# Leaving out dummy matmuls from the second unit on: a fused four-layer linear-attention and expert kernel on eight cores

## Chip, cores and metric

The kernel runs on all 8 cores of one Trainium2 chip. The metric is device time in microseconds (us) of the slowest core; lower is better. The cores do not talk to each other, so the slowest one alone sets the time. Cores 0 to 3 are one die, cores 4 to 7 the other.

## What is computed

The input is x, 4 sequences of 512 tokens with 128 features, all in float32. Four blocks follow each other, each with a residual and a layer norm around it: a cumulative key pooling, a sign-weight linear layer, a linear-attention transformer of four layers, and a mixture of eight experts.

```python
x = layernorm(x + pooled_keys(x))           # block 1
x = layernorm(x + sign_linear(x))           # block 2
for l in range(4):                          # block 3, linear attention, 16 heads of 8
    q, k, v = x@Wq[l]+bq[l], x@Wk[l]+bk[l], x@Wv[l]+bv[l]
    att = causal_linear_attention(elu(q)+1, elu(k)+1, v)
    x = ln(x + att@Wo[l] + bo[l])
    x = ln(x + gelu(x@W1[l]+b1[l])@W2[l] + b2[l])
x = layernorm(x_before_block_3 + ln(x))
top_p, top_idx = top_k(softmax(x@gate_w), 128)   # block 4: each expert takes 128 tokens
x = layernorm(x + scattered(top_p * expert(x[top_idx])))
```

## The kernel before

Two cores share a sequence. Both compute blocks 1 to 3 for all 512 tokens, and each computes the experts for its half. The 512 tokens are two groups of 256. Block 3 is a loop over 8 units, a unit being one layer for one group (unit u is layer u // 2, group u % 2), with one more turn for what is left of the last unit. In turn u the engines do the attention of unit u and, woven in between, the feed-forward part of unit u - 1. The order of work on each engine is written out by hand, and engines meet by semaphores alone.

TensorE (PE) goes in this order through a turn: projections of keys, values and queries (L396, L407, L401), five dummies, transposes of the keys (`keys_to_tokens`, L321), transposes of z1 of the unit before (L483), the chunk states (L423), the first feed-forward product (`mlp_up`, L494), half of the scores (L435), the denominators (L442), the second feed-forward product (`mlp_down`, L504), the other half of the scores, the attention with earlier chunks and within the chunk (`attend_before` L455, `attend_within` L465, both of small tiles of 32 rows or columns), one dummy, the transposes of z2 of the unit before (`norm2_to_features`, L513), and the output projection (`output`, L474). The transposes of z2 give, by a copy on ScalarE (ACT, L795), xT, which the next turn's projections read.

ACT's order in a turn: exponential of the keys (k_exp, L745), the two steps of the reciprocal deviation (lv, rs, L667 and L669), exponential of the queries (L749), four copies to v_blk (L764), the copy of the transposed keys (keys_tm, L758), x1T (L753), four copies of the queries (L770), a table load, four gelu (hidden, L775), a table load, the inverted denominators, and xT. VectorE (DVE): the residual sum y (L1059) with its statistics (L888, L891), the biased values (v_tm), the key map (k_min, kT), z1, the query map, sums and spreads, the masked scores, the second residual sum (L1071), z2, and the quotient attT (`divide`, L1053), which waits for `attend_within`.

`keep_clock(n)` issues n matmuls of the identity with itself into a PSUM bank that nobody reads before it is written again. It waits for nothing and nothing waits for it. Besides the calls in the diff there are others (before the loop, in turns 0, 1 and 8), which stay as they are.

Of the kernel before, what the change touches and what calls it, by code (L numbers as in the profile page):

```python
# [38 lines left out]
def build(nc, a, out):  # L39
# [6 lines left out]
    with ctx:  # L46
# [271 lines left out]
        def _(pe):  # L318
# [9 lines left out]
            def keep_clock(n, bank=4):  # L328


                for _ in range(n):
                    pe.matmul(banks[bank][:, 0:128], ident[:, :], ident[:, :], start=True, stop=True)  # L332

            def norm_to_features(n, k):

                pe.wait_ge(d_z, NT * (n + 1))
                return transpose_tiles(part0(n % G, k), (z0, x1, x2)[n // G][:, n % G])
# [21 lines left out]
            def ffn_to_tokens(g):  # L359
                pe.wait_ge(v_cl, g + 1)  # L360
                transpose_tiles(part0(g, 7), ffn0[:, g].rearrange("p (t d) -> p t d", d=128)).then_inc(p_fT, 1)
# [28 lines left out]
            def project_keys(u):  # L390
                if u == 0:
                    pe.wait_ge(ld_a, 48)
                pe.wait_ge(s_xT, u + 1)
                if u:
                    pe.wait_ge(s_ktm, u)
                pe.matmul(k_ps, w_qkv[:, layer(u), 1, :], xT[:, group(u)], start=True, stop=True).then_inc(pe_k, 1)  # L396

            def project_queries(u):
                if u:
                    pe.wait_ge(s_q, u)  # L400
                pe.matmul(q_ps, w_qkv[:, layer(u), 0, :], xT[:, group(u)], start=True, stop=True).then_inc(pe_q, 1)  # L401

            def project_values(u):
                if u:
                    pe.wait_ge(s_att, u)
                for t in range(NT):
                    mm = pe.matmul(v_ps[:, t * 128:(t + 1) * 128], xT[:, group(u), t * 128:(t + 1) * 128],  # L407
                                   w_qkv[:, layer(u), 2, :], start=True, stop=True)
                mm.then_inc(pe_v, 1)

            def keys_to_tokens(u):
                pe.wait_ge(s_k, u + 1)
                transpose_tiles(kT_ps, kT[:, u % 2].rearrange("p (t d) -> p t d", d=128)).then_inc(pe_kT, 1)

            def states(u):

                pe.wait_ge(s_ktm, u + 1)
                pe.wait_ge(s_vb, RT * (u + 1))
                kv_out = kv_ps.rearrange("p (c t r) -> p t r c", t=NT, r=RT)
                for t in range(NT):  # L420
                    for j in range(4):
                        q = slice(32 * j, 32 * j + 32)
                        mm = pe.matmul(kv_out[q, t, :, :], keys_tm[:, u % 2, t, q], v_blk[:, u % 2, t, :, q],  # L423
                                       start=True, stop=True, skip_group_check=True)
                mm.then_inc(pe_kv, 1)

            def scores(u, i):
                pe.wait_ge(s_kg, 3 * (u + 1))
                pe.wait_ge(s_kp, u + 1)
                pe.wait_ge(s_qj, 4 * (u + 1))  # L430
                if u == 0:
                    pe.wait_ge(s_xT, G)
                for k in range(4):
                    n = 4 * i + k
                    mm = pe.matmul(s_ps[i][:, k * 128:(k + 1) * 128], keys_g[:, u % 2, n, :, :],  # L435
                                   queries_j[:, u % 2, n, :, :], start=True, stop=True)
                mm.then_inc(pe_s, 1)

            def denominators(u):
                pe.wait_ge(s_qk, u + 1)  # L440
                pe.wait_ge(s_kv, u + 1)
                pe.matmul(den_ps, same_head[:, :, :].rearrange("p h e -> p (h e)"), qk_sum[:, u % 2], start=True,  # L442
                          stop=True).then_inc(pe_den, 1)
# [34 lines left out]
            def norm1_to_features(u):  # L478
                if u:
                    pe.wait_ge(s_h, NF * u)  # L480
                for t in range(NT):
                    pe.wait_ge(s_z1, NT * u + t + 1)
                    mm = pe.transpose(z1T_ps[:, t * 128:(t + 1) * 128], z1[:, u % 2, t, :], ident[:, :])  # L483
                mm.then_inc(pe_z1T, 1)

            def mlp_up(u, fs):
                if u == 0:
                    pe.wait_ge(ld_1, 16)
                pe.wait_ge(s_x1T, u + 1)
                for f in fs:  # L490
                    if u and f == 0:
                        pe.wait_ge(s_y2, u)
                        pe.wait_ge(s_xT, min(G + u, UNITS))
                    mm = pe.matmul(h_ps[f], w_1[:, layer(u), f * 128:(f + 1) * 128], x1T[:, u % 2],  # L494
                                   start=True, stop=True)
                mm.then_inc(pe_h, 1)

            def mlp_down(u, fs):
                if u == 0 and fs[0] == 0:
                    pe.wait_ge(ld_2, 16)  # L500
                pe.wait_ge(s_h, NF * u + fs[-1] + 1)
                for f in fs:
                    for t in range(NT):
                        mm = pe.matmul(y2_ps[:, t * 128:(t + 1) * 128], hidden[:, u % 2, f, t * 128:(t + 1) * 128],  # L504
                                       w_2[:, layer(u), f, :], start=(f == 0 and t == 0), stop=(f == NF - 1),
                                       skip_group_check=True)
                if fs[-1] == NF - 1:
                    mm.then_inc(pe_y2, 1)

            def norm2_to_features(u):  # L510
                for t in range(NT):
                    pe.wait_ge(s_z2, NT * u + t + 1)
                    mm = pe.transpose(z2T_ps[:, t * 128:(t + 1) * 128], z2[:, u % 2, t, :], ident[:, :])  # L513
                mm.then_inc(pe_z2T, 1)
# [6 lines left out]
            def own_to_features(g):  # L521

                pe.wait_ge(ld_e, 64)
                pe.wait_ge(g_sel, HALVES)
                pe.wait_ge(f_z, NT * (g + 1))
                for h in range(HALVES):
                    mm = pe.matmul(own_ps[g], x3[:, g, h, :], own_ident[:, h, :], start=(h == 0),
                                   stop=(h == HALVES - 1))
                mm.then_inc(pe_own, 1)
# [50 lines left out]
            for u in range(UNITS + 1):  # L580
                if u < UNITS:
                    if u != 1:
                        project_keys(u)
                    project_values(u)
                    if u != 1:
                        project_queries(u)
                        keep_clock(5)
                if u == 0:
                    ffn_to_tokens(1)
                if u < UNITS:  # L590
                    keys_to_tokens(u)
                if u == 1:
                    keep_clock(8)
                    scores(u, 0)
                if u == UNITS:
                    keep_clock(12)
                if u:
                    norm1_to_features(u - 1)
                if u == UNITS:
                    keep_clock(3)  # L600
                if u < UNITS:
                    states(u)
                if u == 0:
                    keep_clock(4)
                    norm_to_features(5, 0).then_inc(p_x2, 1)
                    keep_clock(0)
                if u:
                    mlp_up(u - 1, (0, 1))
                    mlp_up(u - 1, (2, 3))
                if u < UNITS:  # L610
                    if u != 1:
                        scores(u, 0)
                    denominators(u)
                if u:
                    mlp_down(u - 1, (0, 1))
                    if u == UNITS:
                        own_to_features(0)
                    mlp_down(u - 1, (2, 3))
                if u < UNITS:
                    scores(u, 1)  # L620
                    if u == 0:
                        project_keys(1)
                    attend_before(u)
                    attend_within(u)
                    if u == 0:
                        project_queries(1)
                    keep_clock(1)
                if u and u - 1 < UNITS - G:
                    norm2_to_features(u - 1)
                if u < UNITS:  # L630
                    output(u)
# [820 lines left out]
```

## Time and profile before

| | us |
|---|---|
| median of 3 runs | 198.04 (197.14 to 208.73) |
| the execution profiled | 197.75 |
| its span on the slowest core (core 2) | 196.0 |
| spans of the eight cores | 192.8 to 196.0 |
| PE busy | 167.1 (85%), 2110 passes |
| VectorE busy | 148.5 (76%) |
| ScalarE busy | 120.3 (61%) |

A row of a timeline has the start and the time in us, the engine, the line, the operation, what it writes and reads, the shape and how many instructions were merged; what stands in brackets is the engine's idle time before it and who ended it. A PE matmul in float32 shows as several passes, and the time of a pass includes its way through the array, so that rows of PE overlap. PEld is the load of the stationary operand. The granted clock (PEclk) is given as a share of 2.4 GHz: 1.00 is 2.4 GHz and 0.50 is 1.2 GHz.

### The profile page before, as it was taken

What the parts mean: (1) busy time and instruction counts of PE and PEld (TensorE: products, weight loads), DVE (VectorE), ACT (ScalarE), POOL (GpSimd) and SP (SyncE); (2) the same over time, 40 slices, a digit from 0 to 9 for tenths busy, and PEclk for the clock granted to TensorE, in tenths of its full rate; (3) what the DMA queues carried; (4) which work ended last, traced back from release to release, by engine and by line L of the source; (5) the groups of instructions that cost most, each with busy time, mean ns of one, the idle gap of its engine ahead of it and who ended that gap; (6) DMA issues with size and microseconds to landing.
All of it is one profiled execution on the core that took longest, in us unless ns stands there. A gap on an engine that the chain in (4) does not pass through costs nothing.

```text
span 196.0 us, 5371 instructions; the slowest of 8 cores (192.8 to 196.0 us)
## 1 busy us (share of the span) xinstructions
PE 167.1 (85%) x2110; PEld 147.4 (75%) x2110; DVE 148.5 (76%) x458; ACT 120.3 (61%) x266; POOL 76.2 (39%) x171
## 2 busy tenths in 40 slices
PE   6593497784979798898898897997999999999992
PEld 6462276674878697697696796796788899999992
DVE  2587837994886978978978978978988373899962
ACT  3263347408926976967967957968954546543542
POOL 7980003815912804813804813824703434100020
PEclk9969558999997999999999999999999999999968
DMA  3996938990000000000000000000000000000000
GB/s 86 221 307 141 318 96 303 275 280 9 3 3 0 0 3 2 3 3 0 3 0 3 0 5 2 3 3 0 5 3 0 0 3 0 2 3 0 0 3 27
DMA packets 7849, 10.40 MB, mean 53 GB/s; under 512 B 1168, under 2 KB 4624, under 8 KB 7696
## 3 DMA queue, kind: packets, MB, share of 16 engines
q1 hardware_dynamic: 7824, 10.06, 18.0%
q8 instruction: 17, 0.28, 0.6%
q14 instruction: 8, 0.07, 0.1%
HBM read 9.93 MB, written 0.13 MB: 51 GB/s over the span
## 4 chain that ended last, share of the span: by engine, by line
PE 31%; DVE 30%; ACT 29%; issue 4%; DMA 2%; POOL 1%; SPq 1%; DVEq 0%
PE bank L504 7%; ACT v_blk L764 6%; ACT queries_j L770 6%; ACT L824 5%; DVE q_exp L1186 4%; PE bank L332 4%; DVE top_half L1183 4%; ACT hidden L775 3%; DVE values_g L288 3%; PE bank L396 3%; DVE bn L888 3%; PE bank L455 3%; DMA x_in<-in_x 2%; PE bank L435 2%; PE bank L553 2%
## 5 line engine op out<-in xcount | busy, mean ns | idle before, releaser
L332 PE MATMUL bank<-ident 128*128 128x128 f32 x172 | 27.5, 306 | 1.5 <-POOL ident L1252 1.5
L332 PEld LDWEIGHTS bank<-ident 128*128 128x128 f32 x172 | 25.2, 217 | 2.6 <-POOL ident L1252 1.5
L288 POOL COPY values_g<-v_tm 32x64 f32<-32x64 f32 x64 | 17.2, 269 | 5.4 <-POOL qk_sum L1320 2.0
L504 PEld LDWEIGHTS bank<-w,hidden 128*128 128x128 f32 x128 | 15.0, 191 | 5.8 <-ACT hidden L775 5.7
L435 PE MATMUL bank<-queries_j,keys_g 128*128 128x128 f32 x128 | 17.0, 276 | 2.3 <-ACT queries_j L770 1.8
L504 PE MATMUL bank<-w,hidden 128*128 128x128 f32 x128 | 16.5, 281 | 2.8 <-ACT hidden L775 2.8
L288 DVE COPY values_g<-v_tm 32x64 f32<-32x64 f32 x64 | 17.2, 269 | 2.0
L667 ACT ACTIVATE lv<-mv,ln_eps 128x2 f32<-128x2 f32 (+1 forms) x24 | 7.1, 295 | 19.0 <-DVE mv L891 16.2
L553 PE MATMUL bank<-we,hidden 128*128 128x128 f32 x128 | 18.4, 292 | 0.0
L435 PEld LDWEIGHTS bank<-queries_j,keys_g 128*128 128x128 f32 x128 | 15.9, 191 | 3.2 <-issue 2.7
L861 ACT ACTIVATE hidden<-bank 128x512 f32<-128x512 f32 x16 | 9.5, 597 | 14.0 <-PE bank L546 14.0
L1325 POOL TENSOR_TENSOR res<-z,rows_l 128x256 f32<-128x256 f32 x8 | 6.4, 801 | 29.4 <-DVE z L896 29.4
L553 PEld LDWEIGHTS bank<-we,hidden 128*128 128x128 f32 x128 | 16.9, 207 | 0.0
L546 PE MATMUL bank<-ownT,we 128*128 128x128 f32 x128 | 16.7, 276 | 0.0
L494 PE MATMUL bank<-x1T,w 128*128 128x256 f32 x64 | 15.9, 392 | 0.0
L546 PEld LDWEIGHTS bank<-ownT,we 128*128 128x128 f32 x128 | 15.4, 192 | 0.0
L1016 DVE TENSOR_SCALAR keys_g<-kT,same_g 128x256 f32<-128x256 f32 x24 | 14.2, 643 | 0.0
L1335 POOL TENSOR_TENSOR res<-z,rows_l 128x256 f32<-128x256 f32 x6 | 4.4, 728 | 25.0 <-DVE z L896 25.0
L494 PEld LDWEIGHTS bank<-x1T,w 128*128 128x128 f32 x64 | 11.5, 189 | 3.0 <-ACT x1T L753 1.5
L764 ACT ACTIVATE v_blk<-v_tm 32x256 f32<-32x256 f32 x32 | 13.1, 410 | 0.6
L770 ACT ACTIVATE queries_j<-qT 32x256 f32<-32x256 f32 x32 | 13.1, 410 | 0.6
L775 ACT ACTIVATE hidden<-bank,cols_l 128x256 f32<-128x256 f32 x32 | 12.7, 474 | 0.1
(192 smaller groups left out, 376.5 us busy)
## 6 DMA issues: line engine op xcount, KB each, us to landing
we<-in_we SPq DMA_DIRECT2D x1, 2048.0 KB, 12.4
rows_l<-in_rows_l SPq DMA_DIRECT2D x1, 1792.0 KB, 13.2
w<-in_w SPq DMA_DIRECT2D x1, 1024.0 KB, 17.7
w_qkv<-in_w_qkv SPq DMA_DIRECT2D x1, 768.0 KB, 7.9
x_in<-in_x SPq DMA_DIRECT2D x2, 128.0 KB, 3.5
w<-in_w SPq DMA_DIRECT2D x1, 256.0 KB, 4.6
w_o<-in_w_o SPq DMA_DIRECT2D x1, 256.0 KB, 15.8
rows<-in_rows SPq DMA_DIRECT2D x1, 192.0 KB, 13.6
```

The costliest lines, as they stand in the source:

```text
L288: return eng.tensor_copy(dst[:, :, r, :, g, :], src[:, :, :, g, :])
L332: pe.matmul(banks[bank][:, 0:128], ident[:, :], ident[:, :], start=True, stop=True)
L435: mm = pe.matmul(s_ps[i][:, k * 128:(k + 1) * 128], keys_g[:, u % 2, n, :, :], queries_j[:, u % 2, n, :, :], start=True, stop=True)
L494: mm = pe.matmul(h_ps[f], w_1[:, layer(u), f * 128:(f + 1) * 128], x1T[:, u % 2], start=True, stop=True)
L504: mm = pe.matmul(y2_ps[:, t * 128:(t + 1) * 128], hidden[:, u % 2, f, t * 128:(t + 1) * 128], w_2[:, layer(u), f, :], start=(f == 0 and t ...
L546: mm = pe.matmul(u_ps[i % 3][:, f * 128:(f + 1) * 128], we_1[:, e, f * 128:(f + 1) * 128], ownT[:, g, :], start=True, stop=True)
L553: mm = pe.matmul(y_ps(i), h_e[:, i % 4, f * 128:(f + 1) * 128], we_2[:, i % E, f, :], start=(f == 0), stop=(f == NF - 1))
L764: act.activation(v_blk[q, u % 2, :, r, :], v_tm[q, u % 2], ACT.Copy).then_inc(s_vb, 1)
L770: act.activation(queries_j[q, u % 2, :, j, :], qT[q, u % 2].rearrange("p (n c) -> p n c", c=C), ACT.Copy).then_inc(s_qj, 1)
L775: act.activation(hidden[:, u % 2, f], h_ps[f], ACT.Gelu, bias=cols_l[:, layer(u), 6 + f:7 + f])\
L824: act.preload_act_table_set(GELU)
L1016: dve.tensor_scalar(keys_g[:, u % 2, :, g, :], kT[:, u % 2].rearrange("p (n c) -> p n c", c=C), same_g[:, g:g + 1], None, ALU.mult).then_i ...
```

## The change

In the loop over the turns the five dummies behind the query projection are issued in unit 0 alone (they were issued in every unit but unit 1), and the dummy behind the value product is issued in unit 0 alone (it was issued in every unit). All else is the same.

```diff
@@ -584,7 +584,8 @@
                     project_values(u)
                     if u != 1:
                         project_queries(u)
-                        keep_clock(5)
+                        if u == 0:
+                            keep_clock(5)
                 if u == 0:
                     ffn_to_tokens(1)
                 if u < UNITS:
@@ -624,7 +625,7 @@
                     attend_within(u)
                     if u == 0:
                         project_queries(1)
-                    keep_clock(1)
+                        keep_clock(1)
                 if u and u - 1 < UNITS - G:
                     norm2_to_features(u - 1)
                 if u < UNITS:
```

## Rows read from the trace of the kernel before

**Rows 1.** The page: PE's busy time, and the granted clock in 40 slices.
```profile
PE 167.1 (85%) x2110; PEld 147.4 (75%) x2110; DVE 148.5 (76%) x458; ACT 120.3 (61%) x266; POOL 76.2 (39%) x171
...
PEclk9969558999997999999999999999999999999968
```

**Rows 2.** The cores: span and mean granted clock.
```profile
core 2: 196.0 us, clock 0.944
...
core 5: 194.9 us, clock 0.954
```

**Rows 3.** Timeline of core 2, all engines, the start of unit 4.
```profile
87.95 0.49 PE L332 MATMUL bank<-ident 128*128 128x128 f32 x2
88.06 0.42 DVE L1053 TENSOR_TENSOR attT<-bank,inv_T 128x256 f32<-128x256 f32 x1 [0.34 <-PE bank L465]
...
88.55 0.71 PE L474 MATMUL bank<-w_o,attT 128*128 128x128 f32 x4
...
89.30 0.42 DVE L1059 TENSOR_TENSOR y<-bank,res 128x256 f32<-128x256 f32 x1 [0.81 <-PE bank L474]
...
90.06 0.47 ACT L745 ACTIVATE k_exp<-bank,cols_l 128x256 f32<-128x256 f32 x1 [0.79 <-PE bank L396]
90.16 0.30 DVE L891 BATCH_NORM_AGGREGATE mv<-bn 128x2 f32<-128x6 f32 x2
...
90.49 0.30 ACT L667 ACTIVATE lv<-mv,ln_eps 128x2 f32<-128x2 f32 x1
...
90.73 1.28 PE L332 MATMUL bank<-ident 128*128 128x128 f32 x10
...
91.16 0.48 DVE L997 SCALAR_TENSOR_TENSOR kT<-bank,bias_one,k_min 128x256 f32<-128x256 f32 x1
91.31 1.71 ACT L764 ACTIVATE v_blk<-v_tm 32x256 f32<-32x256 f32 x4
...
93.04 0.38 ACT L758 ACTIVATE keys_tm<-bank 128x256 f32<-128x256 f32 x1
```

**Rows 4.** The chain that ended last, core 2, from 87.2 us: start, length, what.
```profile
88.03 0.42 PE bank L332 x2
```

**Rows 5.** Windows of core 2: length, busy time of PE, PEld, DVE, ACT, POOL; clock; DMA.
```profile
45.00:46.00 1.00, 0.18 (x2) 0.00 (x0) 0.80 (x3) 0.95 (x4) 0.11 (x1) 1.00 0.00 0
...
57.00:58.00 1.00, 0.70 (x34) 0.67 (x35) 0.97 (x4) 0.20 (x1) 0.05 (x1) 0.95 0.00 0
58.00:59.00 1.00, 1.00 (x7) 1.00 (x7) 0.26 (x1) 0.23 (x1) 0.86 (x2) 0.50 0.06 16
...
61.00:62.00 1.00, 1.00 (x8) 0.95 (x7) 0.51 (x2) 0.58 (x4) 0.00 (x0) 0.84 0.00 0
```

**Rows 6.** Windows of core 2: two stretches; last row: line 332's PE, PEld alone.
```profile
88.00:93.48 5.48, 4.48 (x33) 3.79 (x31) 4.46 (x15) 3.83 (x11) 2.43 (x4) 1.00 0.00 0
...
54.69:57.90 3.21, 2.18 (x131) 1.99 (x131) 3.12 (x11) 0.63 (x3) 0.00 (x0) 1.00 0.00 0
...
88.00:93.48 5.48, 1.72 (x12) 1.52 (x12) 1.00 0.00 0
```

**Rows 7.** Windows of core 0: the stretch of attention of unit 1.
```profile
53.70:56.90 3.20, 2.17 (x130) 1.97 (x130) 3.10 (x11) 0.65 (x3) 0.00 (x0) 1.00 0.00 0
```

**Rows 8.** Timeline of core 0, DVE: the quotient attT of units 1 and 2.
```profile
56.85 0.42 DVE L1053 TENSOR_TENSOR attT<-bank,inv_T 128x256 f32<-128x256 f32 x1
...
71.28 0.42 DVE L1053 TENSOR_TENSOR attT<-bank,inv_T 128x256 f32<-128x256 f32 x1 [0.22 <-PE bank L465]
```

**Rows 9.** Timeline of core 2, DVE: the same two.
```profile
57.83 0.42 DVE L1053 TENSOR_TENSOR attT<-bank,inv_T 128x256 f32<-128x256 f32 x1
...
73.50 0.42 DVE L1053 TENSOR_TENSOR attT<-bank,inv_T 128x256 f32<-128x256 f32 x1 [0.22 <-PE bank L465]
```

**Rows 10.** Timeline of core 2, PE: the states and the second feed-forward product.
```profile
93.48 0.64 PE L423 MATMUL bank<-v_blk,keys_tm 128*32 128x128 f32 x16 [0.94 <-ACT keys_tm L758]
...
97.83 2.05 PE L504 MATMUL bank<-w,hidden 128*128 128x128 f32 x16 [0.45 <-ACT hidden L775]
```

## Prediction

> **What bounds the kernel now.** I read the page first: PE is busy 85% of the span, and the line of the granted clock shows 9 in nearly every slice from the eighth on [rows 1]. In that line the reader is to see how much of the kernel runs at the upper level of 2.4 GHz, and that one slice, the thirteenth, breaks a row of nines with a 7. Then the cores' view: the slowest core is core 2 with 196.0 us, and core 5 ends at 194.9 us [rows 2]. The timed execution that was profiled took 197.75 us, so 1.75 us lie outside the span. It is 0.29 us under the median of 198.04 us, so I make the sum against 197.75 us and take no correction to the median.
>
> Third, the timeline of one steady unit start on core 2 [rows 3]. From unit 2 on each unit takes 14.4 to 14.6 us, and three engines share the path: PE up to the value product, then DVE and ACT through projections, normalisation and copies, then PE again for the feed-forward part. The reader is to see there which work follows which, because the dummies stand between real work and could be either a delay or a filler.
>
> **What the change takes out.** `keep_clock(5)` goes in units 2 to 7, six times five dummies, and `keep_clock(1)` in units 1 to 7, seven dummies: 37 dummies. Each is two passes on PE (two passes for one dummy, ten for five, in [rows 3]), so 74 passes go. Nothing is added or moved, no semaphore is touched, and the bank that they write (4) is rewritten by the scores before anything reads it. Passes follow each other at about 0.11 us (ten from 90.73 to 92.01 with the tail of the last), so 1.1 us per unit of PE's time go for the five and 0.22 us for the one.
>
> **The single dummy as a delay.** The chain of waits runs through it: 0.42 us of the chain at 88.03 are this dummy [rows 4]. Taken at its word that is six times 0.42 us, 2.5 us, as only units 1 to 6 have the transpose of z2 behind it. But the chain follows only the input that came last, so I look at the join. Without the dummy the transpose of z2, the copy to xT, the key projection and k_exp (90.06 to 90.53) come 0.22 us earlier. What ACT does next is lv, which waits for the statistics: BATCH_NORM_AGGREGATE ends at 90.16 + 0.30 = 90.46 us, lv starts at 90.49 us [rows 3]. Those statistics come from y at 89.30, which waits for the output projection L474 at 88.55, which waits for attT (88.06 + 0.42 = 88.48), which waits for the value product, in front of the dummy. No link of this second path passes the dummy. So the two inputs of lv are level, and the gain per unit is what separates them, at most 90.49 - 90.46 = 0.03 us. Bounds for six units: 0 and 6 x 0.22 = 1.3 us by issue time (2.5 us by the chain); I take 0.1 us at most and write 0, since the row of the join is nearest. DVE has the same cover: from y at 89.30 on it works without a marked wait.
>
> **The five dummies as a delay.** They stand ahead of the transposes of the keys. The keys kT are ready at 91.16 + 0.48 = 91.64 us; the dummies' last pass starts at about 91.7 us, so PE could begin 0.1 us sooner. The reader of that transpose is ACT's keys_tm at 93.04 us, and ACT is held until then by its own four v_blk copies (91.31 + 1.71 = 93.02 us) [rows 3]. So this edit gains nothing as long as ACT's copies cover it; with that cover gone it would be 0.1 us a unit, 0.6 us in all.
>
> **The dummies as a filler.** What remains is TensorE's clock. In the unit loop of core 2 it was lowered once: the windows from 57:58 to 61:62 have a granted clock of 0.95, 0.50 three times and 0.84, where 0.50 is the level of 1.2 GHz, so it was low for 0.1 + 3 + 0.3 = 3.4 us. At 45:46 it was 1.00 with PE busy 0.18 us [rows 5]. So a thin microsecond does not bring it down by itself. What PE did ahead of the fall is in [rows 6]: from 54.69 to 57.90 us the 131 passes of attention, small ones, gave 2.18 us of busy time in 3.21 us. Core 0 ran the same stretch (53.70 to 56.90, 2.17 us of busy time) and kept its clock [rows 7]. The place is thus at the edge, and whether a core falls there hangs on something that the rows of before don't settle.
>
> Now the stretch that the change thins. From 88.00 to 93.48 us PE is busy 4.48 us in 33 passes, of which the dummies are 1.72 us in 12 passes; 2.76 us in 21 passes would be left [rows 6]. And this stretch follows directly on the same small passes of attention. Today a dense 1.3 us of dummies stands between attention and the 1 us wait for keys_tm; after the change there is small or thin work from the start of attention to the states at 93.48 us. The nearest row with a fall (small passes, 2.18 us of 3.21) and the nearest without (0.18 us busy at 45:46) bracket it: from no fall at all up to one at each of the seven unit starts. I take it to fall at some of them, since the thin stretch comes out longer than the one that already fell on one core in eight. As the slowest of eight cores sets the time, I take two falls on that core. This number is a choice between 0 and 7, not worked out.
>
> The Trainium skill (TensorE: Matmul & The Clock Gate, section "A second HAM failure mode: psum-queue depth-cycling") says that frequent short idle times between groups of matmuls are enough to send the clock back and forth. The trace of before has one such fall in this loop; by that rule the sum is the forecast or worse.
>
> **The price of a fall.** Core 0, without one, needs from attT to attT 71.28 - 56.85 = 14.43 us [rows 8]; core 2, with one, 73.50 - 57.83 = 15.67 us [rows 9]. So it cost 1.24 us. In the changed kernel it would come some 3 us later in the unit, over the states, the first feed-forward product and the scores [rows 10]. Upper bound: 3.4 us at half speed do 1.7 us less work, all of it on the path. Lower bound: PE waits there 0.94 us for keys_tm and 0.45 us for hidden, and if both take up the delay 0.3 us are left. I take 1.24 us, the measured one.
>
> **The sum.** Core 2 without its fall would have ended at 196.0 - 1.24 = 194.8 us, which agrees with core 5 (194.9 us). Two falls on the slowest core: 194.8 + 2 x 1.24 = 197.3 us; gains as a delay: 0. With 1.75 us around the span, 199.0 us, 0.5% over the median of before.
>
> **Rivals.**
> (a) The clock holds everywhere, and the change does nothing that counts: 194.8 + 1.75 = 196.6 us, or 197.75 us if the old fall behind unit 1 stays. For it speaks that PE was nearly idle at 45:46 with the clock at 1.00; against it the fall at 58 us. The Trainium skill (same page, section "Why this matters for your kernels") ties falls to idle gaps of the PE between bursts; by that rule the clock would hold, since the longest wait of PE in the thinned stretch is the 0.94 us for keys_tm [rows 10]; the fall at 58 us, with PE busy 2.18 us of the 3.21 us ahead of it, does not fit that. Chance 0.17.
> (b) The chain is right and the dummies were a delay: 0.22 to 0.42 us in six units and 0.1 us in six, 1.9 to 3.1 us, clock held: 196.6 - 1.9 = 194.7 us, down to 193.5 us. For it speaks the chain, against it the join at lv. Chance 0.07.
> (c) The other side of the forecast: the clock falls at most unit starts. PE then becomes the bound of these units. One mechanism, with this point: slower by over 2% means more than 198.04 x 1.02 = 202.0 us, which is 202.0 - 1.75 - 194.8 = 5.5 us of loss, five falls on one core at 1.24 us or four at 1.7 us. All seven: 194.8 + 7 x 1.24 + 1.75 = 205.2 us. For it speaks that every unit from 2 on has the same thin stretch; against it that core 2's one fall stayed alone although every unit has the same attention. Chance 0.14.
>
> **How the numbers follow.** The forecast (one to three falls on the slowest core) has 0.62. Its own range: one fall at 0.3 us is 196.9 us, three at 1.7 us are 201.7 us. The range from 197.0 to 201.8 us leaves out about half of (a), all of (b) and nearly all of (c). Faster by over 2%, below 194.1 us, needs the lower end of (b): 0.03. Slower by over 2% needs (c): 0.13. Within 2% is the rest, 0.84; 2% is about what a measurement of this kernel can tell from no change.
>
> **What would show it.** Right: in the windows of the changed kernel several cores show the clock at 0.50 for about 3.4 us behind unit starts, in the states and the first feed-forward product; attT to attT is 14.4 us in units without and about 15.7 us in units with a fall; lv starts no earlier against y than now, 1.19 us. Wrong: steady units shorter than 14.4 us (then the dummies were a delay), or a clock of 1.00 through the loop on all cores (then they filled nothing), or units that lose over 1.7 us each (then a fall lasts longer than the one of before).

## The result and the profile after

The changed kernel takes 199.26 us (median of 4 runs, 198.99 to 200.52) where the kernel before, run beside it, takes 197.59 us. The ratio is 1.0115, with a 95% interval from 1.0075 to 1.0156: it is slower by 1.2%, within 2%. The ratio leaves out executions like the one of 208.73 us, in which the cores of a die ran for some per cent longer at a visibly lower clock. The forecast was 199.0 us, which is 0.5% over the kernel before: the time came out close, the change more than twice as large as forecast. In the later rounds of the experiments the kernel before had medians of 198.07, 198.84 and 198.26 us, so small differences are told by the ratio to the runs beside, not by two medians.

First the page of the changed kernel, its span, its engines and its granted clock; the last two lines answer to [rows 1].

```profile
span 197.4 us, 5223 instructions; the slowest of 8 cores (194.3 to 197.4 us)
...
PE 159.7 (81%) x2036; PEld 137.1 (69%) x2036; DVE 147.2 (75%) x458; ACT 120.4 (61%) x266; POOL 76.3 (39%) x171
...
PEclk9969658999999999699999999699999999999997
```

74 passes of PE are gone (2110 to 2036), as counted, and 7.4 us of PE's busy time with them, and the kernel is slower. The line of the clock points to the reason: in a row of nines there are now two slices with a 6, the seventeenth and the twenty-sixth, both in the unit loop. The profiled execution took 199.12 us, so 1.7 us lie outside the span, as before.

The cores of the changed kernel, span and mean granted clock, answer to [rows 2].

```profile
core 0: 194.3 us, clock 0.948
...
core 4: 197.4 us, clock 0.942
...
core 6: 196.4 us, clock 0.928
core 7: 197.2 us, clock 0.919
```

The mean of the eight spans rose from 194.0 to 196.0 us, so the loss is not that of the slowest core alone. Line numbers of the changed kernel are up to one higher than before. Now the windows of the slowest core, core 4, of 1 us each (length; busy time of PE, PEld, DVE, ACT, POOL; granted clock; DMA). They answer to [rows 5]; the last line, the stretch from the end of the value product to the states, answers to [rows 6].

```profile
78.00:79.00 1.00, 0.45 (x16) 0.38 (x16) 1.00 (x2) 0.95 (x4) 0.96 (x2) 0.99 0.00 0
79.00:80.00 1.00, 1.00 (x10) 0.70 (x3) 1.00 (x3) 0.95 (x4) 1.00 (x2) 0.50 0.00 0
...
82.00:83.00 1.00, 1.00 (x7) 0.89 (x6) 0.88 (x4) 0.99 (x4) 0.79 (x4) 0.81 0.00 0
...
73.10:78.55 5.45, 3.31 (x20) 2.25 (x18) 4.48 (x15) 3.85 (x11) 2.68 (x4) 1.00 0.00 2
```

The clock goes to 0.50 at about 79 us, the level of 1.2 GHz, and comes back after 3.4 us. That is one fall. Ahead of it, from 73.10 to 78.55 us, PE was busy 3.31 us in 20 passes, where the same stretch in [rows 6] had 4.48 us in 33 passes. On all eight cores the loop has 18 such falls, two each on cores 0 to 5 and three each on cores 6 and 7, all of them after the projections of one of the units 2 to 7. The kernel before had one in the whole loop, on core 2, and that one behind unit 1.

What a fall costs stands in the quotient attT. Timeline of the changed kernel, core 4, DVE, the ends of units 1, 2 and 3; these answer to [rows 8] and [rows 9].

```profile
58.75 0.42 DVE L1054 TENSOR_TENSOR attT<-bank,inv_T 128x256 f32<-128x256 f32 x1
73.16 0.42 DVE L1054 TENSOR_TENSOR attT<-bank,inv_T 128x256 f32<-128x256 f32 x1 [0.22 <-PE bank L465]
88.61 0.43 DVE L1054 TENSOR_TENSOR attT<-bank,inv_T 128x256 f32<-128x256 f32 x1 [0.34 <-PE bank L465]
```

The first interval, without a fall, is 14.41 us, against 14.43 us in [rows 8]; the second, with the fall at 79 us, is 15.45 us, where units of this parity take 14.55 to 14.57 us without one. A fall costs 0.9 us here; over all cores it is 0.9 to 1.0 us, 0.94 us on average. And it fits the sum over cores: 18 falls at 0.94 us, less the one of 1.24 us that went, are 15.7 us, 2.0 us a core, and the mean span rose by 2.0 us. (Two small terms nearly cancel: the first attT comes 0.2 us later on average, and each unit without a fall is 0.02 us shorter.)

Where the 0.9 us go is in the timeline of the same core, PE and DVE, unit 2 (no fall, 64 to 71 us) and unit 3 (fall, 79 to 86 us).

```profile
64.72 2.00 PE L494 MATMUL bank<-x1T,w 128*128 128x256 f32 x8
68.49 2.05 PE L504 MATMUL bank<-w,hidden 128*128 128x128 f32 x16 [0.44 <-ACT hidden L776]
70.58 0.42 DVE L1072 TENSOR_TENSOR y<-bank,res 128x256 f32<-128x256 f32 x1 [0.83 <-PE bank L504]
...
79.22 3.54 PE L494 MATMUL bank<-x1T,w 128*128 128x256 f32 x8
83.92 1.95 PE L504 MATMUL bank<-w,hidden 128*128 128x128 f32 x16
85.91 0.42 DVE L1072 TENSOR_TENSOR y<-bank,res 128x256 f32<-128x256 f32 x1 [1.50 <-PE bank L504]
```

The first feed-forward product takes 3.54 us instead of 2.00 us. Of the 1.54 us the wait for hidden takes up its 0.44 us and the second product its inner wait of 0.1 us, so that about 1 us reaches the second residual sum y: it comes 12.75 us after attT instead of 11.83 us, 0.92 us later. That is the whole loss of the unit.

### The profile page after: what moved, and what is told of

It is laid out like the page before. It is cut to its first block, busy times and chain, and to the rows that moved or that the text cites. A ratio compares the mean times of both kernels' runs of the same rounds, so it can differ in the third digit from the quotient of the medians.

```text
span 197.4 us, 5223 instructions; the slowest of 8 cores (194.3 to 197.4 us)
## 1 busy us (share of the span) xinstructions
PE 159.7 (81%) x2036; PEld 137.1 (69%) x2036; DVE 147.2 (75%) x458; ACT 120.4 (61%) x266; POOL 76.3 (39%) x171
## 4 chain that ended last, share of the span: by engine, by line
DVE 35%; PE 31%; ACT 23%; issue 5%; DMA 3%; POOL 1%; SPq 1%; DVEq 0%; ACTq 0%
PE bank L504 7%; ACT v_blk L765 6%; DVE bn L889 4%; ACT queries_j L771 4%; DVE q_exp L1187 4%; PE bank L494 4%; DVE top_half L1184 3%; ACT L825 3%; PE bank L435 3%; DVE values_g L288 3%; DMA x_in<-in_x 3%; PE bank L455 3%; PE bank L474 3%; PE bank L332 2%; ACT hidden L776 2%
## 5 line engine op out<-in xcount | busy, mean ns | idle before, releaser
L494 PE MATMUL bank<-x1T,w 128*128 128x256 f32 x64 | 19.0, 448 | 0.0
L332 PE MATMUL bank<-ident 128*128 128x128 f32 x98 | 16.1, 318 | 1.5 <-POOL ident L1253 1.5
L553 PE MATMUL bank<-we,hidden 128*128 128x128 f32 x128 | 16.9, 276 | 0.0
L332 PEld LDWEIGHTS bank<-ident 128*128 128x128 f32 x98 | 15.2, 233 | 2.0 <-POOL ident L1253 1.5
L494 PEld LDWEIGHTS bank<-x1T,w 128*128 128x128 f32 x64 | 13.7, 225 | 3.9 <-ACT x1T L754 1.6
L553 PEld LDWEIGHTS bank<-we,hidden 128*128 128x128 f32 x128 | 15.5, 192 | 0.0
```

Of the source, the lines that this page charges most:

```text
L553: mm = pe.matmul(y_ps(i), h_e[:, i % 4, f * 128:(f + 1) * 128], we_2[:, i % E, f, :], start=(f == 0), stop=(f == NF - 1))
```

## The experiments

Nine kernels were run, each beside the kernel before. The table has what the traces of all eight cores show: falls in the unit loop, and the interval from attT to attT in units without one. Falls were counted in one execution of each kernel.

| kernel | ratio to before (95%) | falls behind unit 1 | falls in units 2 to 7 | steady units, us |
|---|---|---|---|---|
| before | 1 | 1 | 0 | 14.42 to 14.59 |
| changed | 1.0115 (1.0075 to 1.0156) | 0 | 18 | 14.41 to 14.57 |
| five out | 1.0152 (1.0095 to 1.0208) | 0 | 19 | 14.44 to 14.94 |
| one out | 1.0021 (0.9985 to 1.0057) | 2 | 0 | 14.41 to 14.84 |
| five moved | 1.0059 (1.0020 to 1.0099) | 2 | 0 | 14.41 to 14.94 |
| three ones | 1.0124 (1.0063 to 1.0184) | 0 | 0 | 14.85 to 15.03 |
| 32 columns | 0.9975 (0.9943 to 1.0008) | 1 | 0 | 14.42 to 14.58 |
| 2 columns | 1.0184 (1.0114 to 1.0254) | 0 | 16 | 14.42 to 14.58 |
| two of five | 0.9980 (0.9945 to 1.0015) | 0 | 2 | 14.42 to 14.58 |
| eight in unit 1 | 0.9999 (0.9971 to 1.0027) | 0 | 0 | 14.42 to 14.58 |
| four in unit 1 | 0.9996 (0.9965 to 1.0027) | 0 | 0 | 14.42 to 14.59 |

The mean granted clock of all cores, over all the executions that enter a ratio, agrees with the counts: 0.951 to 0.953 in the kernel before, 0.935 in the changed one, 0.931 with the five out, 0.930 with 2 columns, and 0.951 to 0.956 in the seven others. One fall, 3.4 us at half the clock in a span of 196 us, is worth 0.009.

**Each half of the change alone.** The first kernel takes out the five alone.

```diff
                         project_queries(u)
-                        keep_clock(5)
+                        if u == 0:
+                            keep_clock(5)
```

> Only the five dummies behind the query projection go (units 2 to 7); the single ones stay. Theory (the five are a filler that holds the clock at its upper level): two or three falls per core of 3.4 us each at 0.50 in the loop, as with both edits, each at 0.9 to 1.0 us from attT to attT; time as the changed kernel, 198.8 to 199.6 us. Rival (it takes both groups to hold the clock): no fall beyond the odd one of the kernel before, 197 to 198 us.

Measured: 200.57 us, and two or three falls on every core, 19 in all. The five alone are the filler; the rival, that both groups must go, is out. The time is 1 us above the range that was expected. Part of it is units of 14.6 to 14.9 us without a fall on some cores, a wait that the section on the hardware takes up. The second kernel takes out the single dummy alone.

```diff
                     if u == 0:
                         project_queries(1)
-                    keep_clock(1)
+                        keep_clock(1)
```

> Only the single dummy behind the value product goes (units 1 to 7); the five stay. Theory (no delay, and too little of a filler to matter): steady units stay at 14.41 to 14.57 us, no fall in units 2 to 7, perhaps more falls behind unit 1, where the kernel before had its one; 197.0 to 198.5 us. Rival of the chain of waits (the dummy is a delay of 0.22 to 0.42 us a unit): steady units at 14.1 to 14.3 us and 195.5 to 196.5 us.

Measured: ratio 1.0021, no difference that can be told, though the median, 199.25 us, lies above the expected 197.0 to 198.5 us. Units without disturbance take 14.42 and 14.55 us, against 14.43 and 14.57 us with the dummy; the chain had put 0.42 us of each unit on it. No fall in units 2 to 7; behind unit 1 there were two, on cores 2 and 6, where the kernel before had one, too few to tell apart.

**The slack of that place, from the other side.** If the two inputs of lv are level, the dummy gains nothing by going and costs all it takes by growing.

```diff
-                    keep_clock(1)
+                    keep_clock(3 if u else 1)
```

> The kernel before with three dummies instead of one behind the value product in units 1 to 7: 0.44 us more of PE's time ahead of the transposes of z2. Theory (the two inputs of lv are level, so that this place has slack downwards only): each unit with z2's transposes gets longer by about 0.4 us, 14.85 to 15.0 us, six times, 199.8 to 200.8 us, where taking the dummy out gains 0.03 us a unit at most. Rival (PE is not on the path there at all, by 0.2 us or more): under 0.25 us a unit, below 199.3 us.

Measured: 200.28 us, ratio 1.0124, and units of 14.85 to 14.90 us and 15.00 to 15.03 us in turn on every core, 0.42 to 0.46 us over those of before, for 0.44 us of added passes. All of the addition is on the path. Chain of waits of that kernel, slowest core, from 72.5 us (start, length, what):

```profile
72.67 0.86 PE bank L332 x6
73.54 0.23 PE bank L513 x2
...
75.15 0.47 ACT k_exp L745
75.62 0.19 ACT lv L667
```

Here k_exp is what lv waits for. In the changed kernel the same chain, from 73 us on core 4, runs the other way:

```profile
73.16 0.44 DVE attT L1054
...
73.64 0.73 PE bank L474 x4
...
74.39 0.43 DVE y L1060
...
75.58 0.30 ACT lv L668
```

From y to lv it is 1.19 us, as in [rows 3]. With the dummy gone, attT, the output projection and y take its place on the chain at once, 0.02 us a unit faster.

**Is it the place or the amount?** The five come back in the changed kernel, but later on PE.

```diff
+                if 1 < u < UNITS:
+                    keep_clock(5)
                 if u < UNITS:
                     states(u)
```

> The changed kernel with the five dummies back in units 2 to 7, but issued later on PE: behind the transposes of z1, in PE's wait of 1.1 us for keys_tm. Theory (it is the amount of array work between attention and the states that holds the clock, the place within it does not count): no fall in units 2 to 7, steady units at 14.41 to 14.57 us, 196.5 to 198 us. Rival (what counts is that the projections are followed at once by dense work): falls as in the changed kernel, 198.8 to 199.6 us. Second rival: the dummies now delay the states by the part of their 1.3 us that the wait does not cover, 0.2 us a unit, 198 to 199.5 us with the clock held.

Measured: no fall in units 2 to 7 on any core; the two falls, on cores 1 and 7, lie behind unit 1. So five dummies hold the clock in the wait for keys_tm as well as ahead of the transposes of the keys. The second rival does not hold either: most units take 14.42 and 14.55 us. Still the ratio is 1.0059 and the median, 199.36 us, lies above the expected 196.5 to 198 us. Timeline of that kernel, core 0, PE, unit 4:

```profile
89.81 1.28 PE L332 MATMUL bank<-ident 128*128 128x128 f32 x10
91.05 0.65 PE L423 MATMUL bank<-v_blk,keys_tm 128*32 128x128 f32 x16
...
100.23 0.26 PE L465 MATMUL bank<-probs,values_g 128*32 128x32 f32 x4 [0.23 <-issue]
```

The states follow the dummies without a wait. Time is lost elsewhere: in the middle of the value product PE stands still for nothing that the profile names, and this unit takes 14.89 us. Such units come once or twice on six of the eight cores; together they are 0.4 us a core, and the mean span over the executions that enter the ratio is 195.1 us against 194.7 us. That they are the whole loss is not shown.

**Idle gaps, or what runs in them?** Two kernels put 32 multiplications of 32x32 blocks of the identity in the place of the five. Both expectations speak of units 1 to 7, but the edit lies in the branch that leaves unit 1 out, and the trace has 384 such passes, 64 in each of the units 2 to 7. The two kernels differ in one size: 32 moving columns, or 2.

```diff
+            def keep_clock_small(n):
+                for k in range(n):
+                    q = slice(32 * (k % 4), 32 * (k % 4) + 32)
+                    pe.matmul(banks[4][q, 0:32], ident[q, q], ident[q, q], start=True, stop=True,
+                              skip_group_check=True)
...
-                        keep_clock(5)
+                        if u == 0:
+                            keep_clock(5)
+                        else:
+                            keep_clock_small(32)
```

> The kernel before, with the five dummies behind the query projection (and, in unit 1, behind its values) replaced in units 1 to 7 by 32 multiplications of 32x32 blocks of the identity, in the four corners of the array by turns: PE has something to do for about the same 1.1 to 1.3 us, but a sixteenth of the array and a quarter of the columns at a time; the single dummies stay. Theory (what holds the clock is array work, not the lack of idle time): two or three falls per core in the loop, 198.8 to 200.6 us, as without the five. Rival (idle gaps of PE bring the clock down, so any instruction that fills the gap will do): no fall in units 2 to 7, 197 to 198.5 us.

Measured: no fall in units 2 to 7, ratio 0.9975. Besides the fall behind unit 1, core 5 had one behind unit 0 (clock at half from 42.9 us), ahead of the first of the small blocks. The theory of that expectation failed: small blocks hold the clock. What was left was whether any instruction in the gap would do. The second kernel writes `banks[4][q, 0:2]` from two columns of `ident`.

> The small filler of 32 multiplications of 32x32 blocks once more, but with 2 moving columns each instead of 32; the same number of instructions in the same place in units 1 to 7. Theory (the clock follows the columns that run through the array, not the time in which PE has an instruction): falls return, one to three per core in units 2 to 7 of 0.9 to 1.0 us each, 198.8 to 200.6 us. Rival (any instruction that fills the gap will do): no fall in units 2 to 7 as with 32 columns, 197 to 199 us.

Measured: 201.29 us, ratio 1.0184, 16 falls, one to three on each core, at 0.9 to 1.0 us; the time is 0.7 us above the expected range. The rival is out. First the kernel with 32 columns, core 5, timeline of PE and one window (L337 is the small block's line, L429 the states):

```profile
76.79 0.75 PE L337 MATMUL bank<-ident 32*32 32x32 f32 x64
...
79.45 0.64 PE L429 MATMUL bank<-v_blk,keys_tm 128*32 128x128 f32 x16 [0.94 <-ACT keys_tm L767]
...
80.00:81.00 1.00, 1.00 (x8) 0.87 (x5) 1.00 (x3) 0.95 (x3) 1.00 (x3) 1.00 0.00 0
```

Then the kernel with 2 columns, the same place on core 0 and, one unit on, its clock:

```profile
77.20 0.70 PE L337 MATMUL bank<-ident 32*32 32x2 f32 x64
78.07 0.44 PE L321 MATMUL bank<-ident,kT 128*128 128x128 f32 x2 [0.17 <-DVE kT L1006]
...
96.00:97.00 1.00, 1.00 (x3) 0.78 (x3) 0.96 (x3) 0.96 (x3) 0.66 (x4) 0.50 0.00 0
```

64 passes in both, 0.75 and 0.70 us of PE's time as the profile gives it, and the wait for keys_tm is the same 0.94 us; the kernel with 2 columns waits another 0.17 us for kT. With so little difference one holds the clock in all 48 units (2 to 7 on eight cores), and the other loses it 16 times. What was changed between the two is the number of moving columns alone. That the small difference in idle time is not the reason shows in the next kernel.

**How many?** Two dummies instead of five in units 2 to 7.

```diff
-                        keep_clock(5)
+                        keep_clock(5 if u == 0 else 2)
```

> The kernel before with two dummies instead of five behind the query projection in units 2 to 7; the single ones stay. Theory (a filler with a surplus): the clock holds in units 2 to 7, steady units at 14.43 to 14.57 us, 197 to 198.5 us. Rival (all five are needed): falls as without them, 199.5 to 200.6 us.

Measured: ratio 0.9980, not to be told from before. Units 3 to 7 have no fall; in unit 2, cores 0 and 2 fell once each (15.39 us). So five are a surplus in most units, and two are at the edge in unit 2. That unit follows the long wait of unit 1; whether this is why was not tested. Timeline of this kernel, core 0, PE, unit 3:

```profile
74.88 0.61 PE L332 MATMUL bank<-ident 128*128 128x128 f32 x4
75.84 0.44 PE L321 MATMUL bank<-ident,kT 128*128 128x128 f32 x2 [0.35 <-DVE kT L997]
...
77.62 0.64 PE L423 MATMUL bank<-v_blk,keys_tm 128*32 128x128 f32 x16 [0.95 <-ACT keys_tm L758]
```

The two dummies keep PE busy for 0.61 us and leave waits of 0.35 and 0.95 us. That is less busy time and more idle time than with the 64 passes of 2 columns, and yet there were 2 falls instead of 16.

**The odd fall behind unit 1.** PE waits 1.03 us there in the middle of the value product. Eight dummies in that wait, then four:

```diff
                 for n in range(NC):
+                    if u == 1 and n == 4:
+                        keep_clock(8, 0)
```

> The kernel before with eight more dummies in unit 1, in the middle of the value product, where PE waits 1.03 us for the second half of the masked scores. Theory (the odd fall behind unit 1 has the same cause, too little array work ahead of it): no fall behind unit 1 on any core, 14.4 us from attT to attT there instead of 15.5 to 15.7 us on the cores that fell; the time of the slowest core loses up to 1.2 us where it was one of these: 196.5 to 197.5 us, ratio 0.993 to 1.0. Rival (the fall comes from what happens on the core before the loop): a core or two still fall, ratio 1.0.

> The kernel before with four more dummies, eight passes at 0.11 us, in unit 1, in the middle of the value product where PE waits 1.03 us for the second half of the masked scores. Eight dummies there kept the clock up on all cores and cost 0.88 us (16.35 to 17.23 us from attT to attT), since 16 passes at 0.11 us are 1.76 us in a wait of 1.03 us. Theory (four fit the wait and still keep the clock up): no fall behind unit 1 on any core, 16.35 us from attT 0 to attT 1 and 14.43 us from attT 1 to attT 2; the slowest core loses up to 1.2 us in the executions in which it was one that fell; ratio 0.992 to 0.999. Rival (four are too few there): some cores still take 15.4 to 15.7 us from attT 1 to attT 2, ratio 1.0.

Measured: no fall behind unit 1 in either, in the one execution of each that was profiled. Five kernels without any dummy in that wait had none there either (see the table), so this does not show that the dummies prevented one. With four, the mean granted clock over the executions that enter the ratio is 0.952, the same as that of the kernel before beside it. Eight were too many: 16 passes at 0.11 us are 1.76 us, and the interval from the first attT to the second grew by 0.88 us, from 16.35 to 17.23 us on every core. Four fit: 16.34 to 16.35 us. Timeline of the kernel with four, core 5, PE (L467 is the value product there):

```profile
57.73 1.16 PE L332 MATMUL bank<-ident 128*128 128x128 f32 x8
58.84 0.46 PE L467 MATMUL bank<-probs,values_g 128*32 128x32 f32 x32
```

The second half of the product follows the dummies at once. But the time does not move: 0.9996 (0.9965 to 1.0027). One reason may be that the cores start the loop at different times, and a late one can set the end whether or not another one fell: in this profile the first attT is at 40.17 us on one core and 43.03 us on another. No version here beats the kernel before by more than its interval.

## Why the prediction came out as it did

**The dummies as a delay: right.** The join at lv was read as level, worth 0.03 us a unit at most. It was 0.02 us, and the kernel with three dummies showed the same join from the other side, 0.42 to 0.46 us lost for 0.44 us added. The five behind the query projection gained nothing either; the cover named, ACT's v_blk copies, is still what keys_tm waits for (it starts at 78.12 us, PE having waited 0.91 us for kT).

**The dummies as a filler: right in the mechanism, off in its sizes.** Falls came at unit starts, over the states and the first feed-forward product, 3.4 us each, two on the slowest core. That number was a choice between 0 and 7 and came true on six of eight cores; the two cores with three falls ended earlier than the slowest. The price did not: 1.24 us was taken from a fall that lay over the output projection and the projections of keys and values; the new ones lie over the feed-forward product and cost 0.9 us, inside the bounds of 0.3 and 1.7 us; units with a fall take 15.3 to 15.5 us, not about 15.7 us. The thinned stretch came out at 3.31 us of busy time, not 2.76 us: the subtraction took off the dummies' rows in full, although rows of PE overlap. The terms: 194.8 + 2 x 0.9 would be 196.6 us, and the slowest span was 197.4 us. The missing 0.8 us are a term that the sum did not have: core 4 has its first attT at 42.40 us, core 2 of the kernel before had it at 41.48 us, 0.9 us that arose ahead of the loop, where nothing was changed. Over the eight cores of the changed kernel this start lies anywhere from 39.24 to 42.40 us. So the forecast of 199.0 us met 199.26 us with a fall priced 0.34 us too high, twice, and a late start not counted. These two errors nearly cancel, and that the time came out so close is luck: as a change the forecast had 0.5%, and 1.2% was measured.

**The rivals.** (a), the clock holds: out, by 18 falls. (b), the dummies were a delay: out, by the kernels without the single dummy and without the five. (c), falls at most unit starts: no core had more than three in six units. What spoke for (a), a nearly idle microsecond at full clock, was true and does not carry over; one thin stretch says little about another.

The Trainium skill (TensorE: Matmul & The Clock Gate, section "A second HAM failure mode: psum-queue depth-cycling") has short idle times between groups of matmuls send the clock back and forth. The back and forth is what the traces show, 18 times in the changed kernel. That short idle times decide is not what they show: the kernel with two dummies waited 0.35 and 0.95 us in that stretch and fell twice, the one with 2 columns waited 0.17 and 0.94 us and fell 16 times.

The Trainium skill (same page, section "Why this matters for your kernels") ties falls to idle gaps of PE between bursts. The traces of this case do not agree: the longest wait ahead of the fall at 79 us is 1.08 us, and filling time alone did not help; the measurement decides.

## What to carry to other kernels

A dummy that stands on the chain of waits may still cost nothing: look at the other input of the next join before pricing it, and remember that such slack may be one-sided, nothing to win and everything to lose. Before taking a filler out, ask what the engine does in the whole stretch that becomes thin, not only how long its longest gap is; here a filler of 2 moving columns, which kept PE occupied as long as one of 32, did not do the work. And where the slowest of eight cores counts, compare stages on every core, since a late start on one core can hide or imitate what the change does.

## What the runs showed of the hardware that was not expected

- 64 passes of 32x32 with 32 moving columns (0.75 us of PE) held the clock as well as ten full passes (1.28 us); 64 passes with 2 columns (0.70 us) did not. What exactly is counted stays open.
- Falls do not come wherever the stretch is thin. In the changed kernel, with the five out and with 2 columns, two falls that follow each other on a core begin 44.37 or 30.72 us apart, 29 times of 29, and no core fell in two units in a row. They begin 5.2 to 6.6 us behind attT, not at one fixed instruction. What settles which units fall stays open.
- In the kernels with the five out, the one out or the five moved, some units without a fall take 0.1 to 0.5 us longer. On core 1 with the one out and core 0 with the five moved PE or its weight load stands still inside the value product, with "issue" as the reason. These units are always unit 6 with the five out, and always unit 4 or 7 in the two others. Neither the kernel before nor the changed one has them. It may be that the position of the instructions in PE's stream matters; this was not tried.
- The time at which a core has its first attT differs by some 3 us between cores of one execution (39.24 to 42.40 us in the changed kernel), with the clock at half in different stretches ahead of the loop. This spread is larger than what the change costs, 1.2% or 2.3 us.
